# Layer 1's cross attention by whole heads in a bank: three releases a tile, negated maxima, and an interleaved order

**Profile.** How to read it: one execution, slowest core, us unless ns; L and a number is a source line. 1 busy time by engine, 2 the same in 40 slices (tenths; PEclk the granted TensorE clock), 3 DMA queues, 4 the chain that set the end, 5 groups by cost and what they waited for, 6 DMA issues and landing times.

```text
span 2457.9 us, 39254 instructions
## 1 busy us (share of the span) xinstructions
PE 2075.6 (84%) x14933; PEld 1255.8 (51%) x14938; DVE 1694.5 (69%) x2789; ACT 1234.9 (50%) x2936; POOL 658.2 (27%) x537
## 2 busy tenths in 40 slices
PE   5688788888766479999999999999999677888566
PEld 2343555555444234444666666666666355666323
DVE  3557676675878799875677767777677465565677
ACT  1365777858655165545333333333333365676346
POOL 0334867767656262000000000000000132333003
PEclk6788899999887589999999999999999898999777
DMA  4221000000000076545655555444544500000002
GB/s 140 65 77 45 1 1 2 1 1 3 2 1 1 6 275 244 214 189 201 186 161 154 156 149 156 152 154 152 160 151 157 176 1 1 1 1 1 0 0 69
DMA packets 125100, 221.79 MB, mean 90 GB/s; under 512 B 16828, under 2 KB 61745, under 8 KB 124785
## 3 DMA queue, kind: packets, MB, share of 16 engines
q1 hardware_dynamic: 109810, 168.32, 22.6%
q10 hardware_dynamic: 15103, 50.97, 5.2%
HBM read 152.50 MB, written 65.67 MB: 89 GB/s over the span
## 4 chain that ended last, share of the span: by engine, by line
PE 51%; DVE 29%; ACT 12%; issue 4%; DMA 2%; POOL 1%; SPq 0%; DVEq 0%; ACTq 0%
PE ps L436 47%; DVE arena L950 14%; DVE arena L959 7%; ACT arena L1882 6%; DVE arena L953 4%; PE ps L444 3%; ACT arena L1631 3%; DVE arena L956 2%; DVE arena L966 1%; ACT arena L1733 1%; ACT arena L1892 1%; ACT arena L1734 1%; SPq L2066 0%; POOL arena L1997 0%; DMA arena<-share_scratch 0%
## 5 line engine op out<-in xcount | busy, mean ns | idle before, releaser
L436 PE MATMUL ps<-arena 128*128 128x512 f16 (+9 forms) x13703 | 1916.6, 300 | 197.8 <-ACT arena L1882 42.6
L436 PEld LDWEIGHTS ps<-arena 128*128 128x128 f16 (+6 forms) x13708 | 1105.4, 102 | 955.8 <-issue 167.7
L950 DVE TENSOR_TENSOR arena<-arena 128x512 f32<-128x512 f32 (+7 forms) x958 | 720.3, 781 | 163.6 <-ACT arena L1837 111.6
L1631 ACT ACTIVATE arena<-ps,arena 128x512 f32<-128x512 f32 (+2 forms) x480 | 323.9, 686 | 242.6 <-PE ps L436 161.5
L1940 POOL TENSOR_TENSOR arena<-arena 128x4 f32<-128x4 f32 (+3 forms) x50 | 85.1, 1703 | 1144.5 <-DVE arena L953 1144.5
L1837 ACT CAST arena<-arena 128x512 f16<-128x512 f32 x256 | 158.2, 618 | 457.9 <-DVE arena L950 455.9
L1997 POOL TENSOR_TENSOR arena<-arena 128x512 f16<-128x512 f32 (+1 forms) x288 | 345.9, 1221 | 105.2 <-ACT arena L1631 103.9
L444 PE MATMUL ps<-arena 128*128 128x128 f32 (+2 forms) x1230 | 202.2, 306 | 178.6 <-DVE arena L953 97.0
L956 DVE SCALAR_TENSOR_TENSOR arena<-ps,arena 128x512 f32<-128x512 f32 (+4 forms) x317 | 220.6, 698 | 190.8 <-PE ps L436 143.0
L950 DVE TENSOR_TENSOR arena<-ps,arena 128x512 f16<-128x512 f32 (+10 forms) x427 | 222.1, 553 | 185.2 <-ACT arena L1635 47.7
L1631 ACT ACTIVATE arena<-ps 128x512 f16<-128x512 f32 (+1 forms) x512 | 273.3, 606 | 71.3 <-PE ps L436 66.8
(11 more groups left out here) (76 smaller groups left out, 491.1 us busy)
## 6 DMA issues: line engine op xcount, KB each, us to landing
arena<-share_scratch SPq DMA_DIRECT2D x512, 128.0 KB, 3.0
wide_scratch<-arena ACTq DMA_DIRECT2D x96, 512.0 KB, 2.6
arena<-wide_scratch SPq DMA_DIRECT2D x96, 512.0 KB, 4.5
mq_scratch<-arena SPq DMA_DIRECT2D x16, 308.0 KB
vw_scratch<-arena SPq DMA_DIRECT2D x32, 154.0 KB
arena<-mq_scratch SPq DMA_DIRECT2D x16, 308.0 KB, 5.3
arena<-vw_scratch SPq DMA_DIRECT2D x8, 576.0 KB, 6.3
arena<-in_x SPq DMA_DIRECT2D x4, 1024.0 KB, 11.7
```

The costliest lines, as they stand in the source:

```text
L436: return e.matmul(o, l, r, start=start, stop=stop, skip_group_check=True)
L950: return e.tensor_tensor(o, a, b, op)
L1631: return e.activation(o, i, f, bias=bias, scale=scale)
```

**Timings so far.**

| what | us |
|---|---|
| device time, median of 3 runs (2456.37 to 2461.95) | 2461.46 |
| the profiled execution's own time | 2459.69 |
| its span in the profile | 2457.9 |
| busy in the span: PE / PEld / DVE / ACT / POOL | 2075.6 / 1255.8 / 1694.5 / 1234.9 / 658.2 |

**Task.**

```python
q = (x @ Wq).reshape(b, n, h, d).transpose(0, 2, 1, 3)        # h = 16 heads, d = 64
k = (context @ Wk).reshape(b, -1, h, d).transpose(0, 2, 1, 3)
v = (context @ Wv).reshape(b, -1, h, d).transpose(0, 2, 1, 3)
sim = jnp.einsum('bhid,bhjd->bhij', q, k) * scale
attn = jax.nn.softmax(sim, axis=-1)
out = jnp.einsum('bhij,bhjd->bhid', attn, v)
out = out.transpose(0, 2, 1, 3).reshape(b, n, h * d)
return out @ Wo + bo
```

**Change tried.** The banks of scores hold whole heads: 6, 6 and 4 (462, 462 and 308 columns). The entries sim, flip and rest become three entries each, one per bank. VectorE takes three reductions with negate=True in place of one reduction and one multiplication; ScalarE waits per bank for its maxima and raises "sf" per bank. TensorE's "sim" semaphore counts banks. scale(i-1) comes in iteration i behind the first bank's maximum. flip(i-2, n) stands behind the exponentials of bank n on ScalarE, and rest(i-2, n) one bank later on VectorE; the first side entry is between the second and third bank, the gather behind the third flip. Statistics and norms stand between the first and the second bank. The scaling of `bo1B` moves to the head of tile 3's first maximum, with a semaphore "bo1" that GpSimd's bias addition waits for.

```diff
@@ -343,7 +343,9 @@
     GTB, EQ, CS = mg_, other, srt
     FD = [(CS, GTB)[q // 2][:, 1024 * (q % 2):1024 * (q % 2) + 1024].rearrange("p (i e) -> p i e", e=128) for q in range(4)]
 
-    SL = ((0, 512), (512, 1024), (1024, NJ))
+    HEADS1 = ((0, 6), (6, 12), (12, 16))
+    SL = [(77 * h0, 77 * h1) for h0, h1 in HEADS1]
+    PIECES = (((128, 0, 0, 4),), ((128, 0, 4, 8),), ((128, 0, 8, 9), (80, 1, 9, 10)))
     PTL = PT
 
     def sorted_at(g):
@@ -397,24 +399,32 @@
     for i in range(NT + 4):
         g, t = divmod(i, 4)
         if i < NT:
-            ATTEND.append(("sim", i))
+            ATTEND.append(("sim", i, 0))
+        if 1 <= i <= NT:
+            ATTEND.append(("scale", i - 1))
         if g < 7 and t < 2:
             ATTEND.append((("stats", "norm")[t], g + 1))
         if i >= 8 and t in (0, 2, 3):
             ATTEND.append((("last_stats", None, "last_norm", "peak")[t], g - 2))
+        if 2 <= i < NT + 2:
+            ATTEND.append(("flip", i - 2, 0))
+        if i < NT:
+            ATTEND.append(("sim", i, 1))
+        if 2 <= i < NT + 2:
+            ATTEND += [("flip", i - 2, 1), ("rest", i - 2, 0)]
         if i >= 4 and at < len(SIDE):
             ATTEND.append(("side", SIDE[at]))
             at += 1
+        if i < NT:
+            ATTEND.append(("sim", i, 2))
+        if 2 <= i < NT + 2:
+            ATTEND += [("flip", i - 2, 2), ("rest", i - 2, 1)]
         if i >= 4:
             ATTEND.append(("gather", i - 4))
-        if 2 <= i < NT + 2:
-            ATTEND.append(("flip", i - 2))
-        if i < NT:
-            ATTEND.append(("scale", i))
-        if 2 <= i < NT + 2:
-            ATTEND.append(("rest", i - 2))
         if g < 7 and t in (1, 2):
             ATTEND.append(("turn", g + 1, t - 1))
+        if 2 <= i < NT + 2:
+            ATTEND.append(("rest", i - 2, 2))
         if i >= 4 and at < len(SIDE):
             ATTEND.append(("side", SIDE[at]))
             at += 1
@@ -820,19 +830,19 @@
                 narrow(x[1])
 
 
-        def sim(i):
+        def sim(i, n):
             g, t, b = i // 4, i % 4, i // 8
             X_ = MXT[g % 2]
+            n0, n1 = SL[n]
             W.wait_ge("xTh", 2 * (24 + g) + 2)
             W.wait_ge("xTl", 2 * (24 + g) + 2)
             W.wait_ge("op%d" % b, 128)
-            for n, (n0, n1) in enumerate(SL):
-                claim(n)
-                for k in range(2):
-                    m = mm3(bank(n)[:, 0:n1 - n0], [X_[q][:, k, 128 * t:128 * t + 128] for q in range(2)],
-                            [MQ[b][:, q, k, n0:n1] for q in range(2)], k == 0, k == 1)
-                empty[n] = [("sf", 3 * i + n + 1)]
+            claim(n)
+            for k in range(2):
+                m = mm3(bank(n)[:, 0:n1 - n0], [X_[q][:, k, 128 * t:128 * t + 128] for q in range(2)],
+                        [MQ[b][:, q, k, n0:n1] for q in range(2)], k == 0, k == 1)
             m.then_inc(S["sim"], 1)
+            empty[n] = [("sf", 3 * i + n + 1)]
 
         def gather1(j):
             b, T_ = j // 8, PTL[j % 3]
@@ -846,15 +856,15 @@
             m.then_inc(S["av"], 1)
             empty[6] = [("y1", j + 1)]
 
-        def flip(j):
+        def flip(j, n):
+            c0 = 4 * n
             W.wait_ge("pn", j + 1)
-            for n, c0 in enumerate((0, 4, 8)):
-                claim(3 + n)
-                for c in range(c0, min(c0 + 4, 10)):
-                    r_ = 128 if c < 9 else 80
-                    m = tp(bank(3 + n)[0:r_, 128 * (c - c0):128 * (c - c0) + 128], LP[j % 3][:, 128 * c:128 * c + r_], ident)
-                m.then_inc(S["pf"], 1)
-                empty[3 + n] = [("ph", 3 * j + n + 1), ("pl", 3 * j + n + 1)]
+            claim(3 + n)
+            for c in range(c0, min(c0 + 4, 10)):
+                r_ = 128 if c < 9 else 80
+                m = tp(bank(3 + n)[0:r_, 128 * (c - c0):128 * (c - c0) + 128], LP[j % 3][:, 128 * c:128 * c + r_], ident)
+            m.then_inc(S["pf"], 1)
+            empty[3 + n] = [("ph", 3 * j + n + 1), ("pl", 3 * j + n + 1)]
 
         def side(x):
             if x[0] == "flip":
@@ -880,11 +890,11 @@
 
         for x in ATTEND:
             if x[0] == "sim":
-                sim(x[1])
+                sim(*x[1:])
             elif x[0] == "gather":
                 gather1(x[1])
             elif x[0] == "flip":
-                flip(x[1])
+                flip(*x[1:])
             elif x[0] == "turn":
                 turned(mxh, x[2], 7, 24 + x[1])
             elif x[0] == "side":
@@ -1470,9 +1480,6 @@
                 residual(x[1])
 
 
-        W.wait_ge("w2", 128)
-        ts(bo1B, bo1B, gat[:, 5:6], None, ALU.mult)
-
         def side(x):
             if x[0] == "begin":
                 W.wait_ge("w2", 128)
@@ -1498,12 +1505,15 @@
 
         for x in ATTEND:
             if x[0] == "sim":
-                i = x[1]
-                r = i % 3
+                i, n = x[1:]
+                r, (h0, h1) = i % 3, HEADS1[n]
+                if x == ("sim", 3, 0):
+                    W.wait_ge("w2", 128)
+                    ts(bo1B, bo1B, gat[:, 5:6], None, ALU.mult).then_inc(S["bo1"], 1)
                 W.wait_ge("pn", i - 2)
-                W.wait_ge("sim", i + 1)
-                W.after(W.own(red(lsm[r][:, 0:16], bank(0, 3)[:, 0:NJ].rearrange("p (h j) -> p h j", h=16), ALU.max)))
-                ts(lsm[r][:, 0:16], lsm[r][:, 0:16], -1.0, None, ALU.mult).then_inc(S["nm"], 1)
+                W.wait_ge("sim", 3 * i + n + 1)
+                red(lsm[r][:, h0:h1], bank(n)[:, 0:77 * (h1 - h0)].rearrange("p (h j) -> p h j", j=77), ALU.max,
+                    negate=True).then_inc(S["nm"], 1)
             elif x[0] == "stats":
                 W.wait_ge("my", DONE[x[1]] + 2)
                 stats(x[1])
@@ -1537,15 +1547,13 @@
                 W.wait_ge("sf", 3 * i + 3)
                 e.reciprocal(lsm[r][:, 32:48], lsm[r][:, 16:32]).then_inc(S["rc"], 1)
             elif x[0] == "rest":
-                j = x[1]
-                for n, (r_, u0, c0, c1) in enumerate(((128, 0, 0, 4), (128, 0, 4, 8), (128, 0, 8, 9), (80, 1, 9, 10))):
-                    bk = min(n, 2)
-                    W.wait_ge("ph", 3 * j + bk + 1)
+                j, n = x[1:]
+                W.wait_ge("ph", 3 * j + n + 1)
+                for r_, u0, c0, c1 in PIECES[n]:
                     m = tt(PT[j % 3][1][0:r_, c0:c1, :],
-                           bank(3 + bk)[0:r_, 128 * u0:128 * (u0 + c1 - c0)].rearrange("p (c t) -> p c t", t=128),
+                           bank(3 + n)[0:r_, 128 * u0:128 * (u0 + c1 - c0)].rearrange("p (c t) -> p c t", t=128),
                            PT[j % 3][0][0:r_, c0:c1, :], ALU.subtract)
-                    if n != 2:
-                        m.then_inc(S["pl"], 1)
+                m.then_inc(S["pl"], 1)
             elif x[0] == "turn":
                 g, k = x[1:]
                 turned_lo(MXT[g % 2][0], MXT[g % 2][1], k, 7, 24 + g)
@@ -1874,25 +1882,22 @@
 
         for x in ATTEND:
             if x[0] == "sim":
-                i = x[1]
-                r = i % 3
-                W.wait_ge("nm", i + 1)
+                i, n = x[1:]
+                r, (h0, h1) = i % 3, HEADS1[n]
+                W.wait_ge("nm", 3 * i + n + 1)
                 W.wait_ge("pf", 3 * i - 6)
-                for h in range(16):
-                    m = e.activation(LP[r][:, 77 * h:77 * h + 77], bank(0, 3)[:, 77 * h:77 * h + 77], ACT.Exp,
+                for h in range(h0, h1):
+                    m = e.activation(LP[r][:, 77 * h:77 * h + 77], bank(n)[:, 77 * (h - h0):77 * (h - h0) + 77], ACT.Exp,
                                      bias=lsm[r][:, h:h + 1], accum_out=lsm[r][:, 16 + h:17 + h])
-                    if h in (6, 13, 15):
-                        m.then_inc(S["sf"], 1)
+                m.then_inc(S["sf"], 1)
             elif x[0] == "flip":
-                j = x[1]
+                j, n = x[1:]
                 W.wait_ge("av", j - 2)
-                for n, (r_, u0, c0, c1) in enumerate(((128, 0, 0, 4), (128, 0, 4, 8), (128, 0, 8, 9), (80, 1, 9, 10))):
-                    bk = min(n, 2)
-                    W.wait_ge("pf", 3 * j + bk + 1)
+                W.wait_ge("pf", 3 * j + n + 1)
+                for r_, u0, c0, c1 in PIECES[n]:
                     m = e.copy(PTL[j % 3][0][0:r_, c0:c1, :],
-                               bank(3 + bk)[0:r_, 128 * u0:128 * (u0 + c1 - c0)].rearrange("p (c t) -> p c t", t=128))
-                    if n != 2:
-                        m.then_inc(S["ph"], 1)
+                               bank(3 + n)[0:r_, 128 * u0:128 * (u0 + c1 - c0)].rearrange("p (c t) -> p c t", t=128))
+                m.then_inc(S["ph"], 1)
             elif x[0] == "turn":
                 g, k = x[1:]
                 turned_hi(MXT[g % 2][0], k, 7, 24 + g)
@@ -2039,6 +2044,7 @@
             elif x[0] == "gather":
                 j = x[1]
                 y = xs[:, j, :]
+                W.wait_ge("bo1", 1)
                 W.wait_ge("y1", j + 1)
```

**Forecast.** The chain of waits between engines in layer 1's attention was taken as the bound. Terms 13.15 + 6.6 + 12.1 - 3.2 + 1.6 = 30.2, less 3 for the clock, gave 27 off 2459.7: 2432 us, range 2404 to 2451.

**Effect.** Run time went down by 1.6%.

The changed kernel takes 2418.35 us (median of 4 runs, 2418.08 to 2420.37) against 2458.91 (2455.2 to 2461.95) for the kernel before: a ratio of 0.9837, interval 0.982 to 0.9855. The forecast was 2432, within 2404 to 2451. The profiled executions differ by 41.3 us of span (2457.9 to 2416.6).

A forecast was written before the change was run, and what follows sets the result against it.

The forecast's parts named there:

- Start, 13.15: In front of layer 1's attention: first maximum directly behind the residuals, 1924.77 instead of 1937.92, gaining 13.15 us.
- The cycle of a tile: Layer 1's attention, hand-overs between VectorE and ScalarE: a plain tile takes 7.33 us, one with a turn 8.42.
- rival C: Only the start pays, tiles gain nothing because in-order queues wait: 2445 us, 2440 to 2452; chance 0.18 together with E.
- Norms, +1.93 in 13 tiles: Between first and second maximum: GpSimd's scaling holds three of four norms on VectorE, adding 1.93 us in each of 13 tiles.
- the forecast for tiles 16 to 30: Late attention tiles, first maximum to first maximum: 138.7 us against 135.5 before, a loss of 3.2.
- Rival B: The norms are not held by GpSimd's scaling in the 13 tiles: 25 us more gain, 2407 us; chance 0.24.
- Statistics, 9.62: Every fourth tile: two groups of statistics between first and second maximum delay the second exponentials, 9.62 us against 8.79.
- Tiles 4 to 15: Attention tiles that also prepare the next weights: 129.5 us from tile cycle plus side work, a gain of 12.1.
- Clock, -3: TensorE's granted clock dips again in starved or stalled tiles, 1.2 us each in some three: 3 taken off the gain.
- the sign that I had named: TensorE's granted clock should be 1.00 from tile 4 on; otherwise D.
- Rival D: Slower: gaps between banks keep TensorE's clock down and it becomes the bound; 2492 us at 0.66; chance 0.08.

The follow-up runs named there:

- scaling-first kernel: The changed kernel with the reciprocal and scaling of the tile before put ahead of a tile's first maximum: 2422.65 us, ratio 0.9841.
- the kernel with the side work spread: The new banks in the old order, side entries over tiles 2 to 16, third rest and turn's subtraction moved behind the next tile's maxima: 2383.06 us, against 2393.55.

**Why the prediction was right, and where it wasn't.**

**Start, 13.15.** Measured 12.55, with the last residuals 0.7 later; the chain shows no DMA there. Right, but 1.7 of it needed the banks too, as the kernel with the wait moved alone shows.

**The cycle of a tile.** The turn tile of 8.42 and the plain tile of 7.33 (measured 7.34) came out of the durations of the trace before to the hundredth. (The late turn tiles measured hold a norm as well; its 1.29 pass beside the first six exponentials, 1.8, and cost nothing.) So the model of hand-overs was right, and rival C (only the start pays) is out: its mechanism, in-order queues that eat up the gain, shows only in the long side tiles. `negate=True` is free: 462 columns take 0.62 to 0.64, 308 columns 0.47, against 0.61 and 0.45 by the slope. One term was too large: I held TensorE's need at 7.6 after a long tile and at 7.86 elsewhere. The tiles measured are 7.34, two of them in a row, and the kernel with the side work spread, where TensorE is busy all the time, takes 7.52 in such tiles. In the changed kernel TensorE, at 8.55 a tile averaged over four, never was the bound of the late tiles.

**Norms, +1.93 in 13 tiles.** This is the step that failed. The sum let GpSimd win everywhere. It did so in tiles 1, 5, 9, 10, 13 and 14 (3.22 to 3.23 for the four norms; in tile 5 the scaling took 2.93 besides). In the seven of tiles 17 to 30 the norms took 1.29 and the scaling 3.23, off the path. That is 7 x 1.93 = 13.5 us, and with it the forecast for tiles 16 to 30 turns from a loss of 3.2 to a gain of 10.3 (measured 10.15; that it is so close is luck in part, since statistics were 0.4 a tile too small and plain tiles 0.3 to 0.5 too large). Rival B was right for seven of the 13 tiles, the forecast for six, and the measured time lies between their figures (2407 and 2432): the range held because it took in both, not because the term was right. Behind it stands a misreading. I took the row of 354.15 for a norm that began ahead of GpSimd's 354.20 and was held all the same, and concluded against the order of issue. But starts of VectorE's records overlap the end of their predecessor by about 0.1 (in the rows above 2087.15 + 0.62 = 2087.77, and the reciprocal starts at 2087.69), so a start 0.05 ahead says nothing of who came first. The scaling-first kernel shows the rule where the distance is clear.

What it doesn't settle is the changed kernel itself. In each of its norm tiles the norm's record starts 0.15 to 0.17 ahead of GpSimd's (2097.87 and 2098.03; 2010.96 and 2011.13), yet the loser is another before and after tile 16. It isn't chance: in the kernel with the wait kept, whose stage lies 16 us later, it is the same tiles, and so it is in the kernel with statistics later. Nor does it go by whether VectorE had just stood idle: it had in tile 9 but not in tile 10 (first maximum at 2021.28 directly behind its predecessor), and both were held. GpSimd's own idle time does not decide it either: it was 2.59 or more before the scaling in the six tiles of the changed kernel and 2.05 or less in the seven, but in the kernel with statistics later it is 1.38 in tile 1 and 0.53 in tile 9, and VectorE is held in both (3.23 and 3.22). Why the tie falls so stays open.

**Statistics, 9.62.** Measured 10.01. The extra 0.4 comes from one instruction of four columns: 0.65 at 2089.64, where the same one at 2092.04 takes 0.17. It ends at 2090.29, and GpSimd's scaling at 2088.01 + 2.25 = 2090.26. So it, too, stood behind the lock. I had tied the lock to the wide operations only. The price of the place was nearly right (10.01 less the plain 7.34 is 2.7, where the sum had 2.3), and the experiment with statistics later confirms it: 10.02 to 7.42, 2.6 a tile.

**Tiles 4 to 15.** 131.14 against 129.5: single tiles were off by up to 1.5 (tile 8 took 11.62 for 10.1, tile 10 took 13.26 for 11.95, tile 13 took 13.78 for 12.4), the sum by 1.6. In tile 10 TensorE's own timeline shows part of it:

```profile
2031.04 1.09 PE L454 MATMUL ps<-arena 128*128 128x128 f32 x4 [5.59 <-DVE arena L960]
2031.92 2.52 PE L446 MATMUL ps<-arena 128*128 128x462 f16 x6
```

The flip of the side work waits 5.59 for the turn's subtraction, and after it the six score matmuls take 2.52 instead of the 1.33 of a late tile (2101.36).

**Clock, -3.** The dips did come. Windows of the kernel after: one stretch with the flip above, one of the late tiles, one of tiles 0 to 3, and tiles 4 to 15; then tiles 4 to 15 of the kernel before:

```profile
2030.00:2040.00 10.00, 8.96 (x51) 6.39 (x52) 4.68 (x10) 5.58 (x30) 2.28 (x2) 0.74 0.00 1
2080.00:2090.00 10.00, 10.00 (x81) 7.97 (x80) 7.57 (x21) 8.43 (x49) 4.87 (x3) 1.00 0.01 2
1950.00:1960.00 10.00, 8.17 (x60) 5.75 (x61) 6.10 (x18) 8.27 (x48) 4.81 (x3) 1.00 1.04 292
1956.01:2087.15 131.14, 109.45 (x747) 80.22 (x746) 92.02 (x218) 86.40 (x453) 40.46 (x30) 0.91 0.03 9
...
1975.95:2117.52 141.57, 111.43 (x763) 78.12 (x762) 82.53 (x204) 85.10 (x453) 39.39 (x31) 0.92 0.00 1
```

From 1950 to 1960 the clock is 1.00 where it was 0.66, and over tiles 0 to 3 it is 0.94 where it was 0.75. In tiles 4 to 15 it is 0.91, no better than the 0.92 of before; the sign that I had named, 1.00 from tile 4 on, did not show. From 2080 to the last exponentials it is 1.00. Whether the 3 that I took off were the right size can't be told: no run changes the clock alone. Rival D is out: it needed a mean of 0.72 over the stage.

**Order.** That the interleaving costs 23 us was in my working tile by tile (9.62 and 10.35 against the 8.8 that a tile took), but not as a rival: I never asked what the same banks would do in the old order. That could have pointed to a version 25 us better ahead of any run.

**What to carry to other kernels.**

Cut a bank's content at the unit the next engine works on, and let each piece release the next engine: here the exponentials' start after the first piece's maxima was worth 37 us, the maxima's start after the first piece's scores 17. Put background work behind the last piece that another engine waits for, unless it is shorter than what the first piece gives that engine to do: two groups of statistics, 4.3 us between the first and the second piece, cost 2.7 of a tile and 0.1 behind the second and the third (7.42 for 7.34), while 1.2 to 1.3 us of norms or a reduction between them were hidden by the first six exponentials. And where two engines exclude each other, order them by a clear distance (0.33 us was one); a start that is 0.1 to 0.2 us ahead in the trace isn't.

**What the hardware showed that I had not expected.**

- VectorE's four-column TENSOR_SCALAR in f32 is held by GpSimd's running operation as wide ones are (0.65 for 0.17), while a reduction from PSUM (0.57) and the statistics (1.34 to 1.40 for four) run beside it without loss.
- With VectorE's norm and GpSimd's scaling starting within 0.2 us of each other, the loser is the same for a given tile in three kernels, but not the same in all tiles: six times VectorE (3.22 to 3.23 for 1.29), seven times GpSimd (3.23 for 2.25). What decides it is not shown.
- A wait of 6.07 us on TensorE was followed by 18 score matmuls in 5.09 at a granted clock of 0.64, where the same 18 took 3.30 at 1.00: the late release cost more here than the wait.
